# Two 16-head attentions: the maxima pass on four strips and two bank sets, exponentials by two banks, masks issued behind them, the last normalising in two pieces

### Which function is being tuned?

```python
def attention(x, ctx, mask):                      # layers L2 (mask) and L3 (none)
    xn = layernorm(x)
    q, k, v = heads(xn @ Wq + bq), heads(ctx @ Wk + bk), heads(ctx @ Wv + bv)
    scores = q @ k.T / sqrt(8)                    # (2, 16, 512, 77)
    scores = where(mask, -inf, scores)            # L2 only
    return x + (softmax(scores) @ v) @ Wo + bo
```

### What was edited?

The maxima pass forms all four strips of a tile in one go; odd tiles of the first batch use banks 4 to 7, the others banks 0 to 3. The low part of the second batch's queries is made by DVE after the first maximum, both copies of the transposed input are made by ACT, and the first batch's queries are formed ahead of the second batch's transposes. An exponential covers two banks. The mask products of the turned scores have a function of their own, which waits for two strips at a time and is issued ahead of other work. The order of PE's work is changed. In `averages` the sums come ahead of the values and are signalled by themselves. The second batch's sums, inverses and output products go in two pieces of two tiles.

```diff
+        def scores_at(t):
+            return NS if t < TPB and t % 2 else 0
+        pieces = ((range(TPB),), (range(TPB // 2), range(TPB // 2, TPB)))
...
             def attention16(n, k):            # PE
-                norm_transposes(k)
                 def queries_of(b):
+                    norm_transposes(k, tiles=range(TPB * b, TPB * (b + 1)))
                     pe.wait_ge(xnT_b_ok[b], k)
...
                 def scores(t):
-                    for half in range(2):
-                        strips = (2 * half, 2 * half + 1)
-                        if t:
-                            pe.wait_ge(max16_ok, 2 * (NT * n + t - 1) + half + 1)
...
+                    b, i, at = t // TPB, t % TPB, scores_at(t)
+                    if t == 0:
+                        pe.wait_ge(q16_hi_ok, B * n + 1)
+                    elif t == 1:
+                        pe.wait_ge(q16_hi_ok, B * (n + 1))
+                        pe.wait_ge(q16_lo_ok, B * (n + 1))
+                    elif t <= TPB:
+                        pe.wait_ge(max16_ok, 2 * (NT * n + t - 1))
+                    else:
+                        pe.wait_ge(max16_ok, 2 * (NT * n + t))
...
+                    for stationary, moving in ((HI, HI), (HI, LO), (LO, HI)):
+                        if t == 0 and stationary == LO:
+                            pe.wait_ge(q16_lo_ok, B * n + 1)
+                        for g in range(NS):
+                            last = nc.tensor.matmul(bank[:, at + g, 0:RK], ...)
+                            if stationary == LO and g % 2:
+                                last.then_inc(s16_in_psum, 1)
...
+                def strips_free(b, c, half):
+                    r = NR * (B * n + b) + c
                     if b or c:
-                        pe.wait_ge(p16_ok, NS * r)
+                        pe.wait_ge(p16_ok, 2 * (r - 1) + half + 1)
+                    else:
+                        pe.wait_ge(max16_ok, 2 * (NT * n + TPB))
+                    if b == 0 and c == 0 and half == 0:
+                        pe.wait_ge(shiftT_ok, B * n + 1)
+                def masks_turned(b, c):
+                    for half in (1, 0) if b == 0 and c == 0 else (0, 1):
+                        strips_free(b, c, half)
+                        ...                   # 8 mask products of the half
...
                 shift_transposes(0)
+                if n == 0: masks_turned(0, 0)
                 scores_turned(0, 0)
                 scores(TPB + 1)
+                if n == 0: masks_turned(0, 1)
+                scores_turned(0, 1)
                 scores(TPB + 2)
-                scores_turned(0, 1)
+                if n == 0: masks_turned(0, 2)
+                scores_turned(0, 2)
                 scores(TPB + 3)
+                if n == 0: masks_turned(1, 0)
                 shift_transposes(1)
-                scores_turned(0, 2)
                 averages(0, 0)
+                scores_turned(1, 0)
                 averages(0, 1)
-                scores_turned(1, 0)
                 averages(0, 2)
-                sum_transposes(0)
+                if n == 0: masks_turned(1, 1)
                 scores_turned(1, 1)
-                inverse_transposes(0)
+                sum_transposes(0, 0)
                 averages(1, 0)
-                result(0)
+                inverse_transposes(0, 0)
+                if n == 0: masks_turned(1, 2)
                 scores_turned(1, 2)
+                result(0, 0)
                 averages(1, 1)
                 averages(1, 2)
-                sum_transposes(1)
-                inverse_transposes(1)
-                result(1)
+                for part in range(2): sum_transposes(1, part)
+                for part in range(2): inverse_transposes(1, part)
+                for part in range(2): result(1, part)
...
             def exponents(b, c):              # ACT
-                    for g in range(NS):
-                        act.wait_ge(sT16_in_psum, NS * r + g + 1)
-                        nc.scalar.activation(p16T[NS * c + g][0:w, :], bank[0:w, 4 + g, :], ACT.Exp)...
+                    for g in range(0, NS, 2):
+                        act.wait_ge(sT16_in_psum, NS * r + g + 2)
+                        nc.scalar.activation(p16T_pair[(NS * c + g) // 2][0:w, :],
+                                             bank[0:w, 4 + g:6 + g, :]..., ACT.Exp).then_inc(p16_ok, 1)
             def copy_averages(b):
+                    act.wait_ge(sums_done, B * n + b + 1)
+                    for piece in pieces[b]:
+                        nc.scalar.activation(sum16T[:, b, columns(piece)], bank[:, 2, columns(piece)], ACT.Copy)...
                     act.wait_ge(pv16_done, NR * (B * n + b + 1))
-                    nc.scalar.activation(sum16T[:, b, :], bank[:, 2, :], ACT.Copy).then_inc(sum16T_ok, 1)
...
             def attention16(n, k):            # DVE
-                norm_copy(k)
...
+                queries_rest(0)
...
                             nc.vector.tensor_reduce(to, scores, AX.X, ALU.max, negate=True).then_inc(max16_ok, 1)
+                            if t == 0 and half == 0:
+                                queries_rest(1)
```

More of the change, by code:

```diff
@@ L219, in build, with piece_count, columns @@
         w2_flat = w2[:].rearrange("p e j d -> p (e j d)")
-        p16T = [hT_flat[:, S * i:S * (i + 1)] for i in range(8)] + [w2_flat[:, S * i:S * (i + 1)] for i in range(4)]
+        p16T_pair = [hT_flat[:, 2 * S * i:2 * S * (i + 1)] for i in range(4)] + \
+            [w2_flat[:, 2 * S * i:2 * S * (i + 1)] for i in range(2)]
+        p16T = [pair[:, S * i:S * (i + 1)] for pair in p16T_pair for i in range(2)]
+        sums_at, inverse_at = ((3,), (3, 4)), ((3,), (5, 6))
+        pieces = ((range(TPB),), (range(TPB // 2), range(TPB // 2, TPB)))
+        def piece_count(n, b, part):
+            return 3 * n + b + part + 1
+        def columns(piece):
+            return slice(piece[0] * P, (piece[-1] + 1) * P)
+        def scores_at(t):
+            return NS if t < TPB and t % 2 else 0
         o16T = queries
@@ new lines, in scores @@
+                    if n == 0:
+                        if i == 0:
+                            pe.wait_ge(mask_ok, TPB * (b + 1))
+                        for g in range(NS):
+                            nc.tensor.matmul(bank[:, at + g, 0:RK], neg_huge[:], mask_half[:, t, RK * g:RK * (g + 1)],
+                                             start=True, stop=False, skip_group_check=True)
+                    for stationary, moving in ((HI, HI), (HI, LO), (LO, HI)):
+                        if t == 0 and stationary == LO:
+                            pe.wait_ge(q16_lo_ok, B * n + 1)
+                        for g in range(NS):
+                            last = nc.tensor.matmul(bank[:, at + g, 0:RK],
+                                                    q16[stationary][strip(g), b, i * P:(i + 1) * P],
+                                                    keys16[n][moving][strip(g), b, :],
+                                                    start=(n == 1 and stationary == moving), stop=(stationary == LO),
+                                                    skip_group_check=True)
+                            if stationary == LO and g % 2:
+                                last.then_inc(s16_in_psum, 1)
@@ L1143, in averages @@
                         pe.wait_ge(o16T_copied, B * n + b)
[L1144 to L1147, removed]
+                        pe.wait_ge(sum16T_ok, piece_count(n, 0, 0))
                     for g in range(NS):
@@ L1161, in inverse_transposes @@
[L1161 to L1166, removed]
+                    if c == NR - 1:
+                        last.then_inc(sums_done, 1)
+                    for g in range(NS):
+                        last = nc.tensor.matmul(bank[strip(g), 1, :], values16[0:w, n, b, c, g, :],
+                                                p16T[NS * c + g][0:w, :], start=(c == 0), stop=(c == NR - 1))
@@ new lines, in averages, with sum_transposes, inverse_transposes @@
+                    last.then_inc(pv16_done, 1)
+                def sum_transposes(b, part):
+                    pe.wait_ge(sum16T_ok, piece_count(n, b, part))
+                    for i in pieces[b][part]:
+                        last = nc.tensor.transpose(bank[:, sums_at[b][part], i * P:(i + 1) * P],
+                                                   sum16T[:, b, i * P:(i + 1) * P], ident[:])
+                    last.then_inc(sum16_in_psum, 1)
+                def inverse_transposes(b, part):
+                    pe.wait_ge(inv16_ok, piece_count(n, b, part))
+                    for i in pieces[b][part]:
+                        last = nc.tensor.transpose(bank[:, inverse_at[b][part], i * P:(i + 1) * P],
+                                                   inv_rows[:, b, i * P:(i + 1) * P], ident[:])
@@ L1167, in inverse_transposes, with result @@
                     last.then_inc(inv16T_in_psum, 1)
-                def result(b):
-                    pe.wait_ge(o16_ok, B * n + b + 1)
```

(62 more changed lines are left out.)

51 lines of the change are left out of this document (18 added, 33 removed).

### What did one profiled run look like?

How to read it: one execution, slowest core, us unless ns; L and a number is a source line. 1 busy time by engine, 2 the same in 40 slices (tenths; PEclk the granted TensorE clock), 3 DMA queues, 4 the chain that set the end, 5 groups by cost and what they waited for, 6 DMA issues and landing times.

```text
span 521.7 us, 8129 instructions
## 1 busy us (share of the span) xinstructions
PE 448.0 (86%) x2832; PEld 332.7 (64%) x2833; DVE 327.4 (63%) x763; ACT 240.4 (46%) x462; POOL 99.3 (19%) x154
## 2 busy tenths in 40 slices
PE   7879999999999999899999989897837889786095
PEld 4758988999999997689996654543404553332044
DVE  4657787777877776663355667413669731457984
ACT  2646767677776765444422030343162135215811
POOL 4350015303210000252407134000051100000000
PEclk9989999999999999999998789999976759789579
DMA  7779100000000000000000000000000000000001
GB/s 221 222 156 64 12 2 2 1 0 0 0 0 0 0 1 0 1 1 1 1 0 1 0 1 1 1 1 1 0 1 1 0 1 2 1 0 0 0 1 40
DMA packets 28157, 9.64 MB, mean 18 GB/s; under 512 B 17855, under 2 KB 26849, under 8 KB 28129
## 3 DMA queue, kind: packets, MB, share of 16 engines
q1 hardware_dynamic: 26876, 8.66, 10.1%
q10 hardware_dynamic: 1253, 0.61, 0.4%
HBM read 8.74 MB, written 0.52 MB: 18 GB/s over the span
## 4 chain that ended last, share of the span: by engine, by line
PE 73%; DVE 14%; ACT 6%; issue 3%; DMA 1%; POOL 1%; SPq 0%; DVEq 0%; ACTq 0%; POOLq 0%
PE bank L475 7%; PE bank L976 6%; PE bank L835 6%; PE bank L480 6%; PE bank L482 5%; PE bank L481 5%; PE bank L825 4%; PE bank L824 4%; PE bank L1097 4%; PE bank L856 3%; PE bank L1127 2%; PE bank L1301 2%; PE bank L1146 2%; DMA shared<-in_L_xattn_Wo 1%; PE bank L1149 1%
## 5 line engine op out<-in xcount | busy, mean ns | idle before, releaser
L1697 DVE TENSOR_TENSOR probT_lo<-bank,probT_hi 128x512 fp32r<-128x512 f32 (+1 forms) x80 | 55.1, 688 | 23.6 <-ACT probT_hi L1386 23.1
L1386 ACT ACTIVATE probT_hi<-bank 128x512 fp32r<-128x512 f32 (+1 forms) x80 | 47.5, 594 | 42.1 <-PE bank L835 41.9
L1690 DVE TENSOR_REDUCE neg_max<-bank 128x1 f32<-128x589 f32 x64 | 49.2, 768 | 17.9 <-PE bank L825 16.7
L475 PE MATMUL bank<-ones 128*128 128x512 f32 x86 | 53.3, 772 | 1.8 <-POOL ident L552 1.8
L626 POOL TENSOR_TENSOR rstd<-var_eps,minus_half 128x4 f32<-128x4 f32 x14 | 14.7, 1049 | 196.8 <-DVE var_eps L1631 196.8
L1377 ACT ACTIVATE shared<-bank,neg_max 128x589 f32<-128x589 f32 x64 | 48.0, 750 | 5.0 <-DVE neg_max L1690 4.9
L835 PE MATMUL bank<-ident,shared 128*128 128x128 f32 (+1 forms) x320 | 48.0, 272 | 0.4 <-ACT shared L1377 0.4
L835 PEld LDWEIGHTS bank<-ident,shared 128*128 128x128 f32 (+1 forms) x320 | 39.8, 142 | 2.7 <-ACT shared L1377 0.6
L475 PEld LDWEIGHTS bank<-ones 128*128 128x128 f32 x86 | 20.3, 250 | 23.6 <-issue 21.7
L1948 DVE TENSOR_REDUCE max<-bank 128x8 f32<-128x616 f32 x32 | 25.1, 798 | 14.4 <-PE bank L1097 13.9
L1870 DVE SCALAR_TENSOR_TENSOR x_residual<-bank,gate,x_residual 128x128 f32<-128x128 f32 x64 | 17.9, 344 | 24.0 <-PE bank L976 24.0
(11 more groups left out here) (372 smaller groups left out, 1075.0 us busy)
## 6 DMA issues: line engine op xcount, KB each, us to landing
shared<-in_mask_Bx16xSxS_bk SPq DMA_DIRECT2D x8, 154.0 KB, 8.1
shared<-in_L_xattn_Wkv SPq DMA_DIRECT2D x4, 256.0 KB, 6.2
w<-in_L_ffn_W SPq DMA_DIRECT2D x1, 1024.0 KB
shared<-in_L_xattn_Wq SPq DMA_DIRECT2D x2, 256.0 KB, 4.8
x_residual<-in_x ACTq DMA_DIRECT2D x2, 256.0 KB, 6.7
shared<-in_L_xattn_Wo SPq DMA_DIRECT2D x2, 256.0 KB, 7.6
out_x<-x_residual SPq DMA_DIRECT2D x1, 512.0 KB, 3.2
bo<-in_L_xattn_bo SPq DMA_DIRECT2D x3, 64.0 KB
```

Of the source, the lines that this page charges most:

```text
L475: nc.tensor.matmul(bank[:, at, :].rearrange("p (n m) -> p n m", n=4), ones[:], ones[:].unsqueeze(1).to_broadcast([P, 4, P]), start=True, s ...
L1386: nc.scalar.activation(probT[HI][0:n, SLOT[c], :], bank[0:n, PT_BANK[b][c], :], ACT.Copy)\
L1690: nc.vector.tensor_reduce(neg_max[:, b, i:i + 1], scores0(i), AX.X, ALU.max, negate=True)\
L1697: nc.vector.tensor_tensor(probT[LO][0:n, SLOT[c], :], bank[0:n, PT_BANK[b][c], :], probT[HI][0:n, SLOT[c], :].bitcast(F32), ALU.subtract). ...
```

### How fast was the old version?

| what | before |
|---|---|
| three timed runs | median 525.74 us (523.96 to 530.76) |
| profiled execution: time, span | 523.4 us, 521.7 us |
| mean granted PE clock over the span | 0.913 |
| busy share of the span: PE, DVE, ACT | 86%, 63%, 46% |
| granted PE clock, 314 to 331 us (first attention, maxima) | 0.98 |
| granted PE clock, 418 to 424 us (second attention) | 0.50 |
| granted PE clock, 424 to 436 us (second attention) | 0.72 |
| L1948 DVE, all 32 maxima: busy, idle before them | 25.1 us, 14.4 us |

### What did the forecast say?

The prediction took TensorE's chain of waits to bound both attentions, with VectorE setting the maxima's pace after the change. First attention 7.4 us less, second 4.8: 525.7 - 12.2 = 513.5 us, range 508 to 520.

### What happened to the run time?

The kernel now needs 1.2% less time.

| | before | changed |
|---|---|---|
| 20 runs each, median (lowest to highest) | 528.91 us (522.67 to 534.51) | 526.75 us (515.42 to 529.50) |
| ratio to the kernel before | 1 | 0.9883, 95% interval 0.9844 to 0.9921 |
| profiled execution: time, span, mean granted clock | 523.4, 521.7 us, 0.913 | 521.67, 519.9 us, 0.898 |

By the ratio the change is faster by 1.2% (6.2 us of 528.91, interval 4.2 to 8.3), half of the 12.2 us that were forecast. The ratio compares only the faster executions of each kernel and leaves out 12 of the changed kernel's 20, whose mean granted clock was 0.883 to 0.896 against 0.895 to 0.920 in the 8 that it keeps, while the medians of all runs lie only 2.2 us apart.

What follows compares the result with a forecast made beforehand.

Steps and rivals of the forecast that it cites:

- the unlikely way to end slower: Both attentions: TensorE, waiting more often, is granted 1.2 GHz; first attention's work up to 20 us longer, about 537 us; chance 0.03.
- the collision on VectorE: End of each attention: VectorE still normalises batch 0 when the last sums arrive; 1 us more in each.
- scores start 1.4 us sooner: Start of each attention: scores no longer wait behind both batches' queries, which hold TensorE 3.06 us; 1.4 us less.
- four strips at once put the maxima under VectorE's pace: Maxima pass: a tile's products fall below VectorE's 1.6 us; 1.1 us less in the first attention, 0.8 in the second.
- the first attention's middle 3.9 us shorter: Turned masks under the shift's copy, 0.5 us less; three later tiles on four strips and masks behind exponentials, 3.4 less.
- the second attention's middle 0.6 us shorter: Middle of the second attention: no masks, and turned scores wait for ScalarE's exponentials, so only 0.6 us less.
- two pieces at the end, sums first: From last copy of sums to end of output products: 2.0 us less in the first attention, 3.0 in the second.

### Why was the prediction wrong: TensorE's clock fell with the new waits?

The forecast was 525.7 - 12.2 = 513.5 us; measured were 526.75 us and a ratio of 0.9883 (0.9844 to 0.9921), a gain of 6.2 us. The direction and most of the structural gains were right. The step that failed is the price of TensorE's work: the sum took the durations of before and put no term for the clock, which stood in the prediction only as the unlikely way to end slower. The main cause of the missing half is this clock: TensorE was granted 1.2 instead of 2.4 GHz for more of the first attention's start and maxima and of the second attention, and that ate much of what the shorter waits had brought. The number that shows it: one and the same instruction order in the second attention, from the first shift transposes to the end of the averages, took 34.92 us at a mean granted clock of 0.70 and 31.05 us at 0.84. That TensorE's added waits are what lowers the clock is borne out and not proved: with throwaway products in the waits that stretch had 0.84, 0.84 and 0.94 in three profiles but 0.70 in a fourth (and 0.72 with the old order), and without them 0.70 to 0.72 in all six of the changed order.

Term by term, as means of two profiles of each kernel (executions of 523.4 and 531.4 us before, 521.7 and 528.3 us changed), both attentions cut at the same events; the faster execution of each alone shows the same gains and losses, but for the second start, which did not move (4.86 to 4.88):

| term of the sum | forecast | measured | 
|---|---|---|
| start: first input transpose to first score product, first attention | -1.4 | +1.3 (5.6 to 6.9) |
| the same, second attention | -1.4 | +0.2 (4.8 to 5.0) |
| first batch's maxima, first attention | -1.1 | +0.6 (10.2 to 10.8) |
| the same, second attention | -0.8 | -0.4 (8.9 to 8.5) |
| middle (turned masks, later tiles, exponentials), first attention | -3.9 | -4.0 (37.1 to 33.1) |
| the same, second attention | -0.6 | +3.2 (31.8 to 35.0) |
| end, with the collision on VectorE, first attention | -1.0 | -1.6 (5.5 to 3.9) |
| the same, second attention | -2.0 | -1.9 (6.2 to 4.3) |
| sum | -12.2 | -2.7 |

As an estimate, the clock cost about 1.9 us in the first start (6.9 against 5.0 with TensorE fed there), 1.4 in the first maxima (10.8 against 9.4 in a run that kept 2.4 GHz) and 3.9 in the second middle (34.9 against 31.1), some 7 of the 9.5 us by which the profiles missed the sum; the kernel before had paid a part of that too (0.74 and 0.70 in the first start, 0.77 and 0.84 in the second middle). The 2.7 us are of two profiles each, the 6.2 of twenty runs; 1.3 us more lie between the attentions (37.3 to 36.0), and the rest is within what runs of one kernel differ by (14 us from the lowest to the highest run of the changed kernel).

**Forecast: scores start 1.4 us sooner, as they no longer wait for both queries. Wrong in the step itself.** In the kernel before the queries held TensorE 3.06 us, and the forecast took about half of that away. But the first scores still stand behind the second query in TensorE's order, and that query now waits for transposes and a copy that used to run under the first one. At 2.4 GHz in both, the start of the second attention took 4.9 us in the new order and 4.2 with the old start put back into the changed kernel: 0.7 us lost, not 1.4 won. What nearly evens it out in the table is the first product, which no longer waits for the low part of the queries: the four-strip maxima pass alone, in the kernel before, brought that start from 4.8 to 4.2 us. In the first attention the clock came on top: with the new start kept and TensorE fed through its waits, the start took 5.0 us at a clock of 1.00 instead of 7.1 and 6.6 at 0.64 and 0.69.

**Forecast: four strips at once put the maxima under VectorE's pace, 1.1 and 0.8 us less. Right for the pass by itself, undersized, and in the first attention handed back.** Twelve products on four strips take 0.63 us at 2.4 GHz, where six on two strips took 0.62. Put alone into the kernel before, the pass took 8.1 us instead of 10.3, with VectorE busy for 7.2 of them. In the change as a whole 0.7 us of VectorE's time for batch 1's queries moved into the pass, and the clock in it was 0.77 and 0.87 instead of 0.97 and 1.00. At 1.2 GHz a tile with its mask products takes TensorE 2.2 us, more than VectorE's 1.6, so there VectorE did not set the pace: in that attention it waited 12.3 us for TensorE, where it had waited 8.1. In a run of the changed order that kept a clock of 1.00 there (its edit lies behind the pass) the pass took 9.4 us.

**Forecast: the first attention's middle 3.9 us shorter. Right.** Masks behind the exponentials and later tiles on four strips gave 33.1 us in every profile of the changed order, all with TensorE at 2.4 GHz there. Four strips alone, in the old order, left it at 36.6, so the gain came with the order. The two-bank exponentials have little part in it: one-bank ones took 33.3.

**Forecast: the second attention's middle 0.6 us shorter. This was the largest miss, 3.8 us.** The forecast saw that the turned scores would wait for the exponentials, but had no price for the clock in those waits. In the changed kernel the clock was 0.71 and 0.70 there instead of 0.77 and 0.84. Not the order by itself: at 0.84 the old order took 31.0 us and the new one, with throwaway products in its waits, 31.1. Nor is the new order needed for the loss: the denser maxima pass alone, put into the kernel before, came with 34.7 us at 0.74 there in its one profile. But the order has a part in how the clock falls: with the old order put back in this stretch alone the changed kernel took 519.1 us, a ratio of 0.9785 (0.9745 to 0.9826), below the interval of the whole change, and the stretch 32.0 us at 0.79. A fall of the clock stood in the prediction as the way to end slower, with 3 chances in 100; it came in part, and the whole still ended faster.

The Trainium skill, page "TensorE: Matmul & The Clock Gate", section "Part 1: The HAM clock gate", says that the throttled state is the default and activity releases it, and that the moment of the release varies from run to run. The traces agree: cut into stretches of 1 us, the changed kernel's second attention shows 0.50 or 1.00 everywhere but where the clock changes, and the same kernel before had 0.77 there in one execution and 0.84 in the next. A sum that allows for this prices the products at both levels, and not only a wait's own length.

**Forecast: two pieces at the end, sums first, 2.0 and 3.0 us less and 1 us lost to VectorE. Right.** The collision was 0.5 us: with batch 0's normalising put behind batch 1's inverses, the stretch from averages to last output product fell from 3.9 to 3.4 us.

A version that holds the clock bears this out: the changed kernel with the old start, late normalising, a fed start and throwaway products in the second attention's waits ran in 514.88 us, ratio 0.9759 (0.9709 to 0.9808) to the kernel before, with the second attention at 47.4 us instead of 52.7. It beats both kernels. That its ratio is the forecast's own (513.5 of 525.7 is 0.977) is a coincidence, as it holds edits that the forecast did not count. Why the clock fell in one version with throwaway products (0.70) and not in another with the same products in the same stretch (0.84) is not settled.

### What carries over to other kernels?

Where TensorE sets the end, a change that makes its products denser can also make it wait, and the durations of the rows before hold only at the clock of those rows: look at the granted clock of each stretch and price the products at both levels. Before moving a wait off one engine, write TensorE's order down and ask what each product now stands behind; a query moved ahead of a transpose put two copies on the path. Where a wait can't be avoided, products that are overwritten may cost less than the clock that they keep.

### What did the runs show of the hardware?

That the clock could fall with TensorE's waits so short was not expected: in the changed kernel's second attention it was at 1.2 GHz for 27 us in a row, while TensorE was busy 4.92 of 8.48 us in the maxima pass and 29.09 of 34.72 us in the middle, and no idle stretch of TensorE there was over 2.1 us. With the old start and the most added products, busy by the records for 5.18 of 8.85 us in the maxima pass, it stayed at 2.4 GHz through the pass. And a set of four 32-row strips at 2.4 GHz runs as fast as two: 0.63 us for a tile of twelve products of 308 columns, 0.62 us for six.
